# The transposed input of a routed feed-forward kernel, read from DRAM in whole blocks instead of strided rows

## The chip, the cores and the metric

The kernel runs on one core of a Trainium2 chip. The metric is the device time of one execution in microseconds. The profile is one execution recorded by the hardware profiler; its span runs from the first to the last instruction. TensorE is called PE (PEld are its weight loads), VectorE DVE, ScalarE ACT, GpSimd POOL and SyncE SP; SPq is SP issuing transfers.

## The reference

The input x is 32 sequences of 128 tokens with 128 floats. First comes a pooling with a mask per sequence, then a feed-forward layer of eight experts in which each expert picks its 512 best of the 4,096 tokens.

```python
attn_in = jnp.tanh(jnp.einsum('bsd,da->bsa', hidden, W1) + b1)
scores = jnp.einsum('bsa,a->bs', attn_in, v)
p = jax.nn.softmax(masked_scores, axis=-1)          # mask by prompt type: prefix, postfix or cloze
pooled = jnp.einsum('bjl,bld->bjd', p, hidden) / cnt[..., None]
...
scores = (jnp.tanh(xf @ gate_w.T) + 1.0) * 0.5
vals, idx = jax.lax.top_k(scores.T, k)              # k = 512 tokens for each of n = 8 experts
y = _layernorm(xf[flat_idx].reshape(k, n, d), ln_gamma, ln_beta)
h = jax.nn.gelu(jnp.einsum('knd,nfd->knf', y, fc1s) + b1s, approximate=True)
o = (jnp.einsum('knf,ndf->knd', h, fc2s) + b2s) * kept_w[:, :, None]
out = xf.at[flat_idx].add(o.reshape(k * n, d))
x = x + out                                         # xf is the pooled tensor
```

## The kernel before

Every engine has its own hand-written program, and semaphores join them. The order on an engine is the order in the code; no scheduler moves anything.

SP issues the loads in one queue: the parameters pf (L258, W1, gate weights and small vectors), then xT, the constants cb (L265), the first two quarters of x (tile xa, L267), the selector (L270), and the last two quarters of x. The tensor in_xT holds x transposed on the host, 128 features by 4,096 tokens of 4 bytes. It goes to the tile xTs, one feature per partition, in pieces of 512 tokens (G = 4 sequences of S = 128): seven whole pieces (L261) and the eighth in two halves (L263, L264), each with a semaphore of its own. Afterwards SP waits for small rows from ACT before it issues the expert weights w1t (L273) and w2t (L280), and later the results and a table of the pooled rows.

PE starts with ten warm-up matmuls on zeros (L719) that need no input. It then waits for pf and goes through the pieces. The function `hidden` (L727) multiplies W1 with a whole piece for pieces 0 to 3; `gate_logits(0)` (L742) uses the same four pieces again; `hidden_halves` (L735) takes pieces 4 to 7 in two halves of 256 tokens each; `scores` (L752) reduces the tanh values, which ACT forms at L384 for pieces 0 to 3 and at L387 for pieces 4 to 7. A float32 matmul shows as two weight loads and two passes.

From the scores on the steps depend on each other in one series: masked maxima on DVE, exponents on ACT (L410), pooling on PE (L820) with xa and the selector product (L808), a search for each expert's threshold between PE, DVE and ACT, and the writing of the chosen tokens' indices (idx, L627). POOL then gathers rows of the table by these indices (L341) and scatters results (L351), one indirect transfer for every 128 tokens, while PE runs the two layers of each expert.

xTs is also the memory of the expert outputs later (the name `o`), so its name stands in rows of the scatters.

Of the kernel before, what the change touches and what calls it, by code (L numbers as in the profile page):

```python
# [16 lines left out]
S = 128  # L17
D = 128
# [4 lines left out]
TOK = B * S  # L23
K = TOK // E
KT = K // P
G = 4
NG = B // G
# [39 lines left out]
H = 2  # L67


def build(nc, x, xT, params, codes, consts, selector, itok, fc1T, fc2T, b2s, out):  # L70
    table = nc.dram_tensor("gather_table", [TOK, RW2], F32, kind="Internal").ap()

    with ExitStack() as ctx:
        def sb(name, shape, dt=F32):
            return ctx.enter_context(nc.sbuf_tensor(name, shape, dt))

        def sem(name):
            return ctx.enter_context(nc.semaphore(name))
# [7 lines left out]
        xTs = sb("xTs", [P, TOK])  # L86
# [98 lines left out]
        xT_in = [sem(f"xT_in{g}") for g in range(NG)]  # L185
        xT_last = sem("xT_last")
# [69 lines left out]
        @blk.sync  # L256
        def _(sp):
            sp.dma_start(pf[:], params).then_inc(params_in, 16)  # L258
            n = G * S
            for g in range(NG - 1):  # L260
                sp.dma_start(xTs[:, g * n:(g + 1) * n], xT[:, g * n:(g + 1) * n]).then_inc(xT_in[g], 16)  # L261
            m = TOK - n // 2
            sp.dma_start(xTs[:, m - n // 2:m], xT[:, m - n // 2:m]).then_inc(xT_in[NG - 1], 16)  # L263
            sp.dma_start(xTs[:, m:], xT[:, m:]).then_inc(xT_last, 16)  # L264
            sp.dma_start(cb[:], consts).then_inc(consts_in, 16)  # L265
            for c in range(NC):
                sp.dma_start(xa[:, c * CB:(c + 1) * CB, X0:X0 + D],  # L267
                             x[c * CB:(c + 1) * CB].rearrange("b s d -> s b d")).then_inc(x_in[c], 16)
                if c == 1:
                    sp.dma_start(rows[0:3 * B, :], selector).then_inc(selector_in, 16)  # L270

            def load_fc1(e, u):
                sp.dma_start(w1t[:, u, :], fc1T[:, bass.ds(e * F, F)]).then_inc(w1_in[u], 16)  # L273

            out_t = out.rearrange("(b s) d -> s b d", s=S)
            table_t = table.rearrange("(b s) d -> s b d", s=S)
            sp.wait_ge(rows_in, 32)
            for u in range(2):
                load_fc1(u, u)
            sp.dma_start(w2t[:].rearrange("p e c d -> p (e c d)"), fc2T).then_inc(w2_in, 16)  # L280
            sp.dma_start(b2t[:].rearrange("p e d -> p (e d)"),
                         b2s.rearrange("(o e) d -> o (e d)", o=1).to_broadcast([P, E * D])).then_inc(b2_in, 16)
            for c in range(NC):
                sp.wait_ge(res_ready, 2 * (c + 1))
                sp.dma_start(out_t[:, c * CB:(c + 1) * CB, :], res[:, c * CB:(c + 1) * CB, :]).then_inc(res_out, 16)
                sp.dma_start(table_t[:, c * CB:(c + 1) * CB, RES0:], res[:, c * CB:(c + 1) * CB, :]).then_inc(res_out, 16)
            for c in range(NC):
                sp.wait_ge(rstd_ready, c + 1)
                sp.dma_start(table_t[:, c * CB:(c + 1) * CB, 0:XW], pg[:, c * CB:(c + 1) * CB, 0:XW]).then_inc(table_out, 16)
            with sp.Fori(0, E // 2 - 1, 1) as i:  # L290
                for u in range(2):
                    sp.wait_ge(fc1_mm, i * (2 * FC) + (u + 1) * FC)
                    load_fc1(i * 2 + u + 2, u)
            sp.wait_ge(scattered, 16 * KT * E)
# [737 lines left out]
```

## Time and profile before

| | |
|---|---|
| median of three runs | 168.93 us (168.13 to 171.21) |
| the profiled execution | 167.56 us |
| its span | 165.6 us |
| PE, DVE, ACT, POOL busy | 72%, 52%, 32%, 62% of the span |
| DMA packets | 25,915, of them 1,937 under 512 B and 22,545 under 2 KB |
| moved | 23.17 MB, 140 GB/s in the mean over the span |

The profiled execution is 1.96 us longer than its span, the time around the first and the last instruction. Times in a row count from the start of the span. The mean rate of 140 GB/s says little: the loads of the first 21 us and the gathers and scatters of the last 100 us are different stages. PE's busy time has modelled ends, so a busy PE may hide a short wait; a weight load runs beside a matmul and may wait without the matmul waiting.

### The profile page before, as it was taken

How to read it: one execution, taken by the hardware profiler on the slowest of the kernel's cores; microseconds unless marked ns; L12 is line 12 of the kernel's file. 1: busy time of each engine (PE TensorE's matmuls, PEld its weight loads, DVE VectorE, ACT ScalarE, POOL GpSimd, SP SyncE). 2: the span in 40 equal slices, each digit the busy share in tenths (PEclk: the TensorE clock that was granted, in tenths of full speed). 3: DMA queues.
4: the chain of work that ended last, by engine and by line, in shares of the span. 5: the costliest groups of instructions: out<-in, count | busy, mean ns of one | idle time of the engine just before them, and what ended most of it. 6: DMA issues, size and time to landing. Idle time of an engine off the chain costs nothing.

```text
span 165.6 us, 2454 instructions
## 1 busy us (share of the span) xinstructions
PE 119.0 (72%) x735; PEld 86.0 (52%) x740; DVE 85.7 (52%) x325; ACT 52.9 (32%) x143; POOL 102.6 (62%) x95
## 2 busy tenths in 40 slices
PE   7989799222228789897999999990893799907600
PEld 2253688111113377687959586760852758805500
DVE  1597278887887898769375452601520624213200
ACT  3033488388784000032041606050051042402200
POOL 4004068852304018777777887887878787878584
PEclk9999999965555895589999999999599699975985
DMA  2999949999999912335414454455335343434333
GB/s 87 362 336 251 259 122 407 326 299 281 287 218 196 184 26 66 99 99 166 117 62 145 88 95 86 108 71 127 42 32 162 32 64 54 35 79 37 29 32 32
DMA packets 25915, 23.17 MB, mean 140 GB/s; under 512 B 1937, under 2 KB 22545, under 8 KB 25681
## 3 DMA queue, kind: packets, MB, share of 16 engines
q1 hardware_dynamic: 19776, 16.46, 38.4%
q0 software_dynamic: 5696, 6.46, 22.6%
q10 hardware_dynamic: 432, 0.13, 0.3%
q8 instruction: 5, 0.08, 0.2%
q14 instruction: 6, 0.04, 0.1%
HBM read 14.47 MB, written 8.55 MB: 139 GB/s over the span
## 4 chain that ended last, share of the span: by engine, by line
POOL 39%; PE 19%; issue 19%; DVE 11%; DMA 5%; ACT 3%; ACTq 2%; DVEq 0%; POOLq 0%
POOL out L351 24%; POOL zg L341 15%; DMA zg<-gather_table,idx 3%; PE bank L719 3%; PE pair L820 3%; DMA out<-xTs,idx 2%; PE quad L727 2%; PE quad L820 2%; ACT junk L428 2%; PE pair L849 1%; DVE pick L564 1%; PE pair L846 1%; PE bank L918 1%; ACTq L433 1%; PE quad L735 1%
## 5 line engine op out<-in xcount | busy, mean ns | idle before, releaser
L351 POOL DMA_INDIRECT out<-xTs,idx x32 | 48.3, 1508 | 11.5 <-issue 8.8
L341 POOL DMA_INDIRECT zg<-gather_table,idx x32 | 32.6, 1019 | 18.7 <-DVE idx L627 9.3
L442 ACT ACTIVATE hT<-quad,pf 128x512 f32<-128x512 f32 x28 | 18.9, 688 | 67.2 <-PE quad L905 67.1
L918 PEld LDWEIGHTS bank<-w2t,hT 128*128 128x128 f32 x256 | 33.3, 206 | 3.1 <-issue 2.9
L918 PE MATMUL bank<-w2t,hT 128*128 128x128 f32 (+1 forms) x256 | 33.8, 289 | 0.0
L905 PE MATMUL quad<-yT,w1t 128*128 128x512 f32 (+1 forms) x80 | 31.9, 547 | 1.6 <-DVE yT L648 0.8
L640 DVE TENSOR_SCALAR zn<-zg 128x128 f32<-128x128 f32 x32 | 9.2, 362 | 29.2 <-DMA zg<-gather_table,idx 29.1
L905 PEld LDWEIGHTS quad<-yT,w1t 128*128 128x128 f32 x80 | 16.1, 214 | 12.1 <-issue 11.0
L891 PE MATMUL pair<-pf,zn 128*128 128x128 f32 x32 | 6.9, 338 | 14.7 <-DVE zn L640 14.7
L657 DVE TENSOR_TENSOR osum<-bank,b2t 128x256 f32<-128x256 f32 x16 | 6.8, 422 | 17.3 <-PE bank L918 17.3
L317 POOL TENSOR_TENSOR pg<-xa,pg 128x512 f32<-128x512 f32 x8 | 9.5, 1184 | 6.7 <-DVE pg L539 6.7
L879 PEld LDWEIGHTS pair<-hot_id,hot_b 128*32 128x32 f16 (+2 forms) x128 | 11.3, 163 | 2.8 <-DVE hot_id L615 2.8
L891 PEld LDWEIGHTS pair<-pf,zn 128*128 128x128 f32 x32 | 4.2, 164 | 16.1 <-DVE zn L640 15.8
L879 PE MATMUL pair<-hot_id,hot_b 128*32 128x16 f16 (+2 forms) x128 | 11.8, 250 | 1.0 <-DVE hot_id L615 1.0
L846 PE MATMUL pair<-cb 128*128 128x1 bf16 x12 | 2.2, 186 | 14.2 <-ACT junk L428 14.2
L551 DVE SCALAR_TENSOR_TENSOR junk<-ws,pf 128x256 bf16<-128x256 f32 x26 | 11.7, 485 | 0.7 <-issue 0.3
L846 PEld LDWEIGHTS pair<-cb 128*128 128x128 bf16 x12 | 1.2, 104 | 15.2 <-ACT junk L428 15.2
L648 DVE TENSOR_SCALAR yT<-pair,pf 128x512 f32<-128x512 f32 (+1 forms) x10 | 7.0, 701 | 3.0 <-PE pair L891 2.9
L719 PE MATMUL quad<-warm 128*128 128x512 bf16 x22 | 8.1, 501 | 0.6 <-issue 0.6
L327 POOL TENSOR_SCALAR var<-var 128x8 f32<-128x8 f32 x4 | 0.8, 205 | 11.8 <-ACT sq L433 11.8
L456 ACT ACTIVATE hT<-quad,pf 128x256 f32<-128x256 f32 x8 | 3.6, 474 | 13.4 <-PE quad L905 13.3
L433 ACT ACTIVATE sq<-pg 128x128 f32 x20 | 7.7, 386 | 0.0
(143 smaller groups left out, 167.7 us busy)
## 6 DMA issues: line engine op xcount, KB each, us to landing
gather_table<-pg SPq DMA_DIRECT2D x4, 552.0 KB, 10.1
xa<-in_x SPq DMA_DIRECT2D x4, 512.0 KB, 9.2
w1t<-in_fc1T SPq DMA_DIRECT2D x8, 256.0 KB, 2.9
w2t<-in_fc2T SPq DMA_DIRECT2D x1, 2048.0 KB, 9.0
out<-pg SPq DMA_DIRECT2D x4, 512.0 KB, 8.7
gather_table<-pg SPq DMA_DIRECT2D x4, 512.0 KB, 8.1
xTs<-in_xT SPq DMA_DIRECT2D x7, 256.0 KB, 5.3
hT<-in_selector SPq DMA_DIRECT2D x1, 768.0 KB, 11.1
```

Of the source, the lines that this page charges most:

```text
L317: pool.tensor_tensor(res[:, bs, :], xa[:, bs, X0:X0 + D], pg[:, bs, X0:X0 + D], ALU.add).then_inc(res_ready, 1)
L341: pool.indirect_dma_start(zg[:, e % RING, j, :], None, table, bass.IndirectOffsetOnAxis(ap=idx[:, e, j:j + 1], axis=0)).then_inc({0: gathe ...
L351: pool.indirect_dma_start(out, bass.IndirectOffsetOnAxis(ap=idx[:, e, j:j + 1], axis=0), o[:, e, j, :], None, compute_op=ALU.add if e else ...
L433: act.activation(sq[:, n % SQ, :], pg[:, bass.ds(i * per + (early + n), 1), X0:X0 + D], ACT.Square, bias=pg[:, bass.ds(i * per + (early + ...
L442: act.activation(hT[:, u, c, :], ps_f[c], ACT.Gelu_apprx_tanh, bias=pf[:, bass.ds(e * FC + (B1S_ + c), 1)]).then_inc(gelu_ready, 1)
L551: dve.scalar_tensor_tensor(junk[:, c, :], ws[:], state[:, u, 0:1], state[:, u, 4 + c:5 + c].to_broadcast([P, 2 * P]), ALU.subtract, ALU.is ...
L640: ins = dve.tensor_scalar(zn[:, u, j, :], zg[:, e % RING, j, X0:X0 + D], zg[:, e % RING, j, MEAN:MEAN + 1], zg[:, e % RING, j, ONE:ONE + 1 ...
L719: pe.matmul(into, warm[:, 0:P], warm[:], start=True, stop=True)
L879: mm = pe.matmul(ps_idx[r:r + n * BW, 0:n * AW], hot_b[:, e:e + n, :, t].rearrange("p e b -> p (e b)"), hot_id[:, e:e + n, :, t].rearrange ...
L891: mm = pe.transpose(ps_z[:, j * P:(j + 1) * P], zn[:, u, j, :], ident)
L905: mm = pe.matmul(ps_f[c][:, cs], w1t[:, u, c * P:(c + 1) * P], yT[:, u, cs], start=True, stop=True)
L918: mm = pe.matmul(ps_o[h][:, j * D:(j + 1) * D], hT[:, u, c, t * P:(t + 1) * P], w2t[:, bass.ds(e, 1), c, :].rearrange("p o d -> p (o d)"), ...
```

## The change

The host hands xT over in two tensors. The first, in_xT, holds seven blocks, each the transpose of 512 tokens (128 features by 512 tokens, 256 KB in one run of DRAM). The second, in_xT_end, holds two blocks of 128 features by 256 tokens (128 KB each). Each of SP's nine transfers reads one block. Before, each read 128 rows of 2 KB (1 KB for the halves) that lie 16 KB apart. The destination, the size, the semaphore and the place in the queue of each transfer are the same, and the instructions of all engines stand in the same order. The transposition was and is done by the host before the kernel starts.

```diff
-def build(nc, x, xT, params, codes, consts, selector, itok, fc1T, fc2T, b2s, out):
+def build(nc, x, xT, xT_end, params, codes, consts, selector, itok, fc1T, fc2T, b2s, out):
...
             n = G * S
             for g in range(NG - 1):
-                sp.dma_start(xTs[:, g * n:(g + 1) * n], xT[:, g * n:(g + 1) * n]).then_inc(xT_in[g], 16)
+                sp.dma_start(xTs[:, g * n:(g + 1) * n], xT[g]).then_inc(xT_in[g], 16)
             m = TOK - n // 2
-            sp.dma_start(xTs[:, m - n // 2:m], xT[:, m - n // 2:m]).then_inc(xT_in[NG - 1], 16)
-            sp.dma_start(xTs[:, m:], xT[:, m:]).then_inc(xT_last, 16)
+            sp.dma_start(xTs[:, m - n // 2:m], xT_end[0]).then_inc(xT_in[NG - 1], 16)
+            sp.dma_start(xTs[:, m:], xT_end[1]).then_inc(xT_last, 16)
...
-        "xT": np.ascontiguousarray(x.reshape(TOK, D).T),
+        "xT": np.ascontiguousarray(x.reshape(NG, G * S, D)[:NG - 1].transpose(0, 2, 1)),
+        "xT_end": np.ascontiguousarray(x.reshape(2 * NG, G * S // 2, D)[2 * NG - 2:].transpose(0, 2, 1)),
```

## Rows read from the trace of the kernel before

**Rows 1.** The chain that ended last, its shares of the span by line

```profile
POOL out L351 24%; POOL zg L341 15%; DMA zg<-gather_table,idx 3%; PE bank L719 3%; PE pair L820 3%; DMA out<-xTs,idx 2%; PE quad L727 2%; PE quad L820 2%; ACT junk L428 2%; PE pair L849 1%; DVE pick L564 1%; PE pair L846 1%; PE bank L918 1%; ACTq L433 1%; PE quad L735 1%
```

**Rows 2.** Pieces of that chain up to 13 us: start us, us, what

```profile
1.18 4.45 PE bank L719 x10
...
5.64 2.87 PE quad L727 x7
...
11.46 0.47 ACT hid L387
```

**Rows 3.** PE's weight loads in time: start us, us, line [idle before <-releaser]

```profile
4.14 0.15 PEld L719 LDWEIGHTS bank<-warm 128*128 128x128 bf16 x1 [0.28 <-issue]
4.57 0.15 PEld L719 LDWEIGHTS bank<-warm 128*128 128x128 bf16 x1 [0.28 <-issue]
5.61 0.18 PEld L727 LDWEIGHTS quad<-xTs,pf 128*32 128x32 f32 x2 [0.88 <-issue]
6.53 0.18 PEld L727 LDWEIGHTS quad<-xTs,pf 128*32 128x32 f32 x2 [0.74 <-DMA xTs<-in_xT]
7.21 0.14 PEld L727 LDWEIGHTS quad<-xTs,pf 128*32 128x32 f32 x2 [0.50 <-DMA xTs<-in_xT]
7.89 0.11 PEld L727 LDWEIGHTS quad<-xTs,pf 128*32 128x32 f32 x1 [0.54 <-DMA xTs<-in_xT]
...
8.57 0.11 PEld L735 LDWEIGHTS quad<-xTs,pf 128*32 128x32 f32 x1
```

**Rows 4.** Stretches: length, busy us of PE, PEld, DVE, ACT, POOL, PEclk, DMA, GB/s

```profile
4.00:10.50 6.50, 6.49 (x36) 2.56 (x37) 4.45 (x16) 0.69 (x1) 0.00 (x0) 1.00 1.04 363
10.50:13.50 3.00, 2.40 (x28) 1.47 (x23) 2.62 (x4) 0.84 (x2) 0.08 (x1) 1.00 1.25 310
13.50:17.50 4.00, 2.96 (x21) 1.19 (x17) 2.36 (x7) 1.77 (x4) 1.86 (x5) 1.00 1.01 216
```

**Rows 5.** Transfers as SP issues them, in time

```profile
1.19 3.51 SPq L261 DMA_DIRECT2D xTs<-in_xT  x7
...
5.25 0.61 SPq L264 DMA_DIRECT2D xTs<-in_xT  x1
...
7.65 3.13 SPq L270 DMA_DIRECT2D hT<-in_selector  x1
```

**Rows 6.** From issue to landing, lines L261 (seven pieces) and L264

```profile
DMA to landing us min/median/max: 4.3/5.3/5.7
...
DMA to landing us min/median/max: 5.4/5.4/5.4
```

**Rows 7.** PE's weight loads, the last of the hidden layer

```profile
10.77 0.12 PEld L735 LDWEIGHTS quad<-xTs,pf 128*32 128x32 f32 x2
```

**Rows 8.** Single half microseconds, columns as in rows 4

```profile
6.50:7.00 0.50, 0.50 (x3) 0.18 (x2) 0.23 (x2) 0.00 (x0) 0.00 (x0) 1.00 1.03 311
...
7.50:8.00 0.50, 0.50 (x6) 0.11 (x7) 0.43 (x3) 0.00 (x0) 0.00 (x0) 1.00 1.09 418
...
21.50:22.00 0.50, 0.50 (x5) 0.50 (x5) 0.50 (x1) 0.36 (x1) 0.00 (x0) 1.00 0.00 0
...
25.00:25.50 0.50, 0.50 (x5) 0.36 (x4) 0.36 (x2) 0.50 (x3) 0.31 (x2) 1.00 1.57 496
```

**Rows 9.** Transfers of the page: KB each, median us from issue to landing

```profile
w1t<-in_fc1T SPq DMA_DIRECT2D x8, 256.0 KB, 2.9
...
hT<-in_selector SPq DMA_DIRECT2D x1, 768.0 KB, 11.1
```

**Rows 10.** PE's matmuls in time, the last of the warm-up

```profile
5.00 0.63 PE L719 MATMUL bank<-warm 128*128 128x512 bf16 x1
```

**Rows 11.** PE's matmuls in time, the first that reads the selector

```profile
22.38 0.38 PE L808 MATMUL bank<-hT,parts 98*128 98x512 bf16 x1
```

**Rows 12.** The chain, its first gather

```profile
61.60 1.55 POOL zg L341
```

## The prediction, made before the changed kernel was run

> **What bounds the kernel now.** I read the chain of waits first. Its two largest lines are on POOL, the scatters L351 with 24% of the span and the gathers L341 with 15% [rows 1]; the first gather starts at 61.60 us [rows 12]. Nothing of xT is left to load then, so the change can act only on what comes before: on when PE may use the pieces of xT, and through that on when the first expert's indices are ready. Of the stretch before 13 us the chain holds PE without a break from 1.18 us on: ten warm-up matmuls to 5.63, seven passes of the hidden layer in 2.87 us, and then gate logits, halves and scores to 11.46, where ACT takes over with its tanh L387 [rows 2]. No transfer of xT stands in that chain.
>
> The weight loads say something else at first sight: those of L727 waited three times for a transfer of xT, 0.74, 0.50 and 0.54 us. They start at 6.53, 7.21 and 7.89, and the first load of L735, which needs the next piece, at 8.57 [rows 3]. The step is 0.68 us each time, so these are the landings of pieces 1 to 4, at 262,144 B in 0.68 us, 385 GB/s. But a weight load runs ahead of the matmul that uses it. The matmuls themselves were not held up: PE was busy for 6.49 of the 6.50 us from 4.0 to 10.5 [rows 4], and its seven passes of L727 took 0.41 us each [rows 2], 0.82 us for the two passes of a piece. A piece lands each 0.68 us and is worked off in 0.82 us, so the transfers run ahead. Piece 3 is in by 7.89; its first pass is the seventh, about 5.64 + 6 x 0.41 = 8.1 us. The last half piece is issued at 5.25 us [rows 5] and takes 5.4 us to land [rows 6], so it is in at 10.65. The last weight loads of L735 start at 10.77 [rows 7]. Slack of the transfers over PE is thus 0.2 us at piece 3 and 0.12 us at the last half: little, but on the side on which faster transfers buy nothing. That busy time is partly modelled, which is why the other reading is kept below as a rival.
>
> **The change part by part.** Removed: the reads of 128 rows of 2 KB at a pitch of 16 KB (4096 floats) for each of seven pieces, and of rows of 1 KB for the two halves. Added: the same rows, read from one block of 256 KB or 128 KB. The queue's instructions, their number, their order, semaphores and destinations stay. In SBUF each partition still takes a run of 2 KB (or 1 KB), so nothing in the code makes the pieces fewer or longer on that side. What can alter is the rate at which the same pieces come.
>
> First term, the rate. Over 4.0 to 10.5 us the 16 DMA engines moved 363 GB/s at a busy share of 1.04 [rows 4], and single half microseconds of the stretch in which the pieces land lie between 311 and 418 GB/s [rows 8]. A gain is bounded from above by the fastest half microsecond near it, 418, and at the far end by 496 GB/s at 25.0 us, when loads and stores run together [rows 8]. A loss is bounded by what other blocks that are contiguous in DRAM did: the selector, 768 KB as 96 rows of 8 KB, comes mostly between 13.5 and 17.5 us, where the rate is 216 GB/s [rows 4]; it is issued before the last two loads of xa, and 4.0 us at 216 GB/s is 864 KB, about its size. I take 418, because it belongs to the same destination and the same row length: 262,144 B then takes 0.63 us, 0.05 less per piece.
>
> There is a second hint that the pitch costs little. The weight tiles w1t are also 128 rows of 2 KB at a pitch of 16 KB, and with little else in the queues they land 2.9 us after issue [rows 9], against 4.3 us for the quickest piece of xT [rows 6].
>
> Second term, what of it lies on the path. Piece 0: its weight load starts at 5.61, 0.88 us idle after the last one of the warm-up at 4.57; those stand 0.43 us apart [rows 3], so the last warm-up matmul, which starts at 5.00 [rows 10], should be through at 5.43. Piece 0 lands no earlier than 1.19 + 4.3 = 5.49 us [rows 5, 6]. If it came sooner, PE could start up to 5.63 - 5.43 = 0.2 us earlier; at the rate taken it comes 0.05 us sooner. Pieces 1 to 7: 0, covered by PE's passes. If that cover were gone, all eight would count: 8 x 0.05 = 0.4 us, and at 496 GB/s, 0.53 us a piece, 8 x 0.15 = 1.2 us.
>
> Third term, the loads behind xT on the same queue: the constants, xa and the selector come up to 0.4 us sooner. The selector is in at 7.65 + 11.1 = 18.75 us [rows 5, 9], its first reader L808 starts at 22.38 [rows 11], and the DMA engines have nothing to do at 21.5 [rows 8]. Nobody on PE waits for them: 0.
>
> Fourth, does a shift at 11 us arrive at the end? The first gather follows on the first expert's indices [rows 12]. Everything from the scores to there is one series of dependent steps, so a shift passes through unchanged.
>
> Sum: 0.05 (piece 0) + 0 + 0 = 0.05 us less, with ends at 0 and 0.2. The profiled execution is 167.56 us, 165.6 of it span; it becomes 167.5. The median of the three runs before, 168.93, is 1.37 above the profiled one, and I set the sum against it: 168.88, and 168.8 as the time, a little toward the first rival.
>
> The Trainium skill, "Perfetto Trace Analysis", section "Contiguity and DMAs", says that contiguity matters for a transfer only within one SBUF partition's line; these lines stay as they are, and by that the sum would be 0 and the time 168.93. No row here tests it on one tensor, which the trace after will.
>
> **The rivals.** 1. The transfers do pace PE, and the modelled ends hide it. For it: the loads at 6.53, 7.21, 7.89 and 8.57 follow the landings one by one [rows 3], and the last half is in only 0.12 us before its use. Against it: 0.82 us of passes per piece against 0.68, and a chain without a DMA step. Time: 168.93 - 0.4 = 168.5, and 167.7 at the far bound. A rule gives this more room. In "DMA: Bandwidth & Descriptors", section "Latency and other measured facts", the Trainium skill has loads slowed where the rows in DRAM stand a large power of two apart, measured from 512 KiB upward; 16 KB is far below, and the 385 GB/s and the w1t rows speak against a heavy loss here.
>
> 2. The change moves no transfer at all: same rows, same engines, same rate, and 0.68 us stays 0.68. For it: the unchanged SBUF side, and the w1t landing. Time: 168.93.
>
> 3. Slower: reads packed into one block of 256 KB collide in DRAM more than reads spread over 2 MB. For it: the contiguous selector at 216 GB/s beside xT's 363. Against it: the selector covers 96 partitions rather than 128, in rows four times as long, so it differs in more than where its rows lie. Price: xT is 2,097,152 B, 5.78 us at 363 GB/s. At 310 GB/s, as between 10.5 and 13.5 us [rows 4], it is 6.76 us, 1.0 more, 0.9 after the slack of 0.12: 169.8. At 216 it is 9.71 us, 3.9 more, 3.8 after the slack: 172.7. It decides as soon as the last half lands after 10.77; 2% (3.4 us) is passed below 2,097,152 B / (5.78 + 3.5 us) = 226 GB/s.
>
> **How the numbers follow.** Forecast 0.45, rival 1 0.15, rival 2 0.27, rival 3 0.11 (0.04 of it beyond 2%), and 0.02 for a gain beyond 2% that I can't place. The range takes in rival 1's far bound, 167.7, and the mild price of rival 3, 169.8; two of the three runs lie 0.8 us apart without any change, half of which goes on either end: 167.3 to 170.2. A measurement of this kernel tells about 2% from no change. Faster by that 0.02, within it 0.93, slower 0.05.
>
> **What the profile after would show.** Step one right: weight loads of L727 and L735 for pieces 1 to 4 start 0.60 to 0.68 us apart, the count of DMA packets stays near 25,915. Step two right: seven passes of L727 still take about 2.87 us, and ACT's L387 starts at 11.3 to 11.5. Rival 1: L387 starts 0.3 us or more earlier, by as much as the landings. Rival 3: weight loads more than 0.82 us apart, and PE idle before L727 or L735 on a transfer of xT. I would be wrong if the new tensors' place in DRAM altered other loads, or if packets of another size showed up in the count.

## The result, and the profile after

The changed kernel takes 169.72 us in the median of 22 runs (168.19 to 170.52), the kernel before, run beside it, 168.22 us in 22 runs. The ratio is 1.0096, 95% interval 1.0077 to 1.0115: a loss of 1.6 us, clear of the noise, where the prediction had a gain of 0.1. It lies within 2% and within the range that was given, but on the other side of no change.

The profiled execution after has 169.36 us and a span of 167.4. The pieces of its chain of waits that answer to [rows 2] and [rows 12] (start us, us, what):

```profile
1.19 5.24 DMA xTs<-in_xT
6.43 0.14 issue
6.57 2.86 PE quad L727 x7
...
12.38 0.46 ACT hid L387
...
53.26 10.22 DMA gather_table<-pg
63.48 0.29 issue
63.78 1.54 POOL zg L341
```

The warm-up matmuls have gone from the chain. In their place stands the first transfer of xT, from its issue at 1.19 us to 6.43. The seven passes of L727 take 2.86 us as before, 2.87, but start 0.93 us later, and ACT's tanh L387 with them, 0.92 us. PE's own row has the wait, 1.62 us for the first piece, where the row before has none:

```profile
6.57 2.86 PE L727 MATMUL quad<-xTs,pf 128*32 128x512 f32 x7 [1.62 <-DMA xTs<-in_xT]
```

The time from issue to landing of the seven pieces, 4.3/5.3/5.7 us in [rows 6], is now 0.9 to 1.0 us longer:

```profile
DMA to landing us min/median/max: 5.2/6.2/6.7
```

The weight loads, against [rows 3]:

```profile
4.13 0.31 PEld L719 LDWEIGHTS bank<-warm 128*128 128x128 bf16 x2 [0.26 <-issue]
6.53 0.14 PEld L727 LDWEIGHTS quad<-xTs,pf 128*32 128x32 f32 x2 [2.09 <-issue]
7.33 0.14 PEld L727 LDWEIGHTS quad<-xTs,pf 128*32 128x32 f32 x2 [0.66 <-DMA xTs<-in_xT]
8.12 0.14 PEld L727 LDWEIGHTS quad<-xTs,pf 128*32 128x32 f32 x2 [0.65 <-DMA xTs<-in_xT]
8.80 0.11 PEld L727 LDWEIGHTS quad<-xTs,pf 128*32 128x32 f32 x1 [0.55 <-DMA xTs<-in_xT]
...
9.48 0.11 PEld L735 LDWEIGHTS quad<-xTs,pf 128*32 128x32 f32 x1
```

Piece 0 is used at 6.53 in place of 5.61. From there the pieces follow at 0.80, 0.79, 0.68 and 0.68 us, under the 0.82 us that PE needs for one. From the first pass to the tanh PE takes 5.81 us, 5.82 before. So the loss at the tanh is made before the first piece is in. Two stretches of the kernel before (columns as in [rows 4]; the last two are the busy share of the DMA engines and GB/s):

```profile
2.00:5.00 3.00, 3.00 (x9) 1.06 (x7) 0.00 (x0) 1.49 (x2) 0.67 (x3) 1.00 0.60 209
6.00:9.50 3.50, 3.50 (x22) 1.21 (x21) 2.78 (x9) 0.46 (x1) 0.00 (x0) 1.00 1.05 372
```

And the same two of the changed kernel:

```profile
2.00:5.00 3.00, 2.94 (x9) 0.93 (x7) 0.00 (x0) 1.49 (x2) 0.67 (x3) 1.00 0.42 117
6.00:9.50 3.50, 2.94 (x14) 0.80 (x16) 2.66 (x15) 0.00 (x0) 0.00 (x0) 1.00 1.06 400
```

Later, from 6 to 9.5 us, the kernel with blocks moves more, 400 GB/s against 372; this counts all loads, and the pieces themselves come no closer together than the 0.68 us of before. In the start, from 2 to 5 us, it moves 117 in place of 209. And it isn't xT alone that comes late: the first instruction of DVE that needs the two loads of the 32 prompt types, which ACT issues at 0.74 and 1.19 us and which the change doesn't touch, waits longer. Before:

```profile
5.27 0.18 DVE L477 TENSOR_SCALAR ty<-ty_i 128x32 f32<-128x32 int32 x1 [3.54 <-DMA tc_i<-in_itok]
```

After:

```profile
6.27 0.18 DVE L477 TENSOR_SCALAR ty<-ty_i 128x32 f32<-128x32 int32 x1 [4.54 <-DMA tc_i<-in_itok]
```

The count of packets is 25,914, as in the all-strided kernel below, so the transfers weren't cut into more or fewer packets.

Of the 1.8 us of span, 0.92 are there at L387. From L387 to the first gather before took 50.14 us (61.60 - 11.46), after 51.40: in this execution the last store of the table, 10.22 us in the chain, landed after the indices were ready and held the gather. The rest of the program is 0.4 us shorter (103.6 against 104.0). Whether the part of the table belongs to the change is taken up below.

### The profile page after: what moved, and what is told of

The parts are those of the page before. It is cut to its first block, busy times and chain, and to the rows that moved or that the text cites. A ratio compares the mean times of both kernels' runs of the same rounds, so it can differ in the third digit from the quotient of the medians.

```text
span 167.4 us, 2454 instructions
## 1 busy us (share of the span) xinstructions
PE 122.8 (73%) x735; PEld 89.6 (53%) x740; DVE 86.2 (51%) x325; ACT 52.9 (32%) x143; POOL 101.7 (61%) x95
## 2 busy tenths in 40 slices
DMA packets 25914, 23.17 MB, mean 138 GB/s; under 512 B 1936, under 2 KB 22544, under 8 KB 25680
## 4 chain that ended last, share of the span: by engine, by line
PE 36%; POOL 23%; DMA 15%; issue 12%; DVE 7%; ACT 4%; ACTq 2%; DVEq 0%; SPq 0%; POOLq 0%
POOL out L351 16%; PE quad L905 10%; PE bank L918 9%; DMA gather_table<-pg 6%; POOL zg L341 6%; DMA zg<-gather_table,idx 3%; DMA xTs<-in_xT 3%; PE pair L820 2%; PE pair L879 2%; PE pair L891 2%; DMA out<-xTs,idx 2%; PE quad L727 2%; PE quad L820 2%; ACT junk L428 2%; PE pair L849 1%
## 5 line engine op out<-in xcount | busy, mean ns | idle before, releaser
L341 POOL DMA_INDIRECT zg<-gather_table,idx x32 | 31.8, 993 | 20.0 <-DMA gather_table<-pg 10.5
L918 PEld LDWEIGHTS bank<-w2t,hT 128*128 128x128 f32 x256 | 35.2, 216 | 3.2 <-issue 2.9
L905 PE MATMUL quad<-yT,w1t 128*128 128x512 f32 (+1 forms) x80 | 34.9, 589 | 1.6 <-DVE yT L648 0.8
L918 PE MATMUL bank<-w2t,hT 128*128 128x128 f32 (+1 forms) x256 | 35.7, 300 | 0.0
L905 PEld LDWEIGHTS quad<-yT,w1t 128*128 128x128 f32 x80 | 17.9, 236 | 13.0 <-issue 11.5
L306 POOL CAST parts<-sm 32x128 bf16<-32x128 f32 x1 | 0.5, 463 | 11.7 <-DVE sm L511 11.7
```

The source lines that it names most:

```text
L341: pool.indirect_dma_start(zg[:, e % RING, j, :], None, table, bass.IndirectOffsetOnAxis(ap=idx[:, e, j:j + 1], axis=0)).then_inc({0: gathe ...
L905: mm = pe.matmul(ps_f[c][:, cs], w1t[:, u, c * P:(c + 1) * P], yT[:, u, cs], start=True, stop=True)
L918: mm = pe.matmul(ps_o[h][:, j * D:(j + 1) * D], hT[:, u, c, t * P:(t + 1) * P], w2t[:, bass.ds(e, 1), c, :].rearrange("p o d -> p (o d)"), ...
```

## The experiments

Three theories at first. A: the first block read at the start is slow to get going. B: the tensors lie elsewhere in DRAM now, and that alone matters. C: each block costs a little. Four kernels hold both layouts, the old tensor in_xT and the new blocks (in_xTb, in_xT_end), and differ only in which one each transfer reads. BLOCKS stands for the list of pieces read as blocks.

```diff
-                sp.dma_start(xTs[:, g * n:(g + 1) * n], xT[:, g * n:(g + 1) * n]).then_inc(xT_in[g], 16)
+                src = xTb[g] if g in BLOCKS else xT[:, g * n:(g + 1) * n]
+                sp.dma_start(xTs[:, g * n:(g + 1) * n], src).then_inc(xT_in[g], 16)
...
```

**All strided** (BLOCKS is empty, the halves strided).

> Both layouts of xT lie in DRAM (the old tensor and the two new ones, 2 MB more in all); all nine transfers read the old, strided one. Theory A (the first block read at the start is slow to get going): as the kernel before, ratio 1.000, first weight load of L727 at 5.6 us. Theory B (the tensors' places in DRAM matter, not how xT is read): as the changed kernel or otherwise off, ratio near 1.010, first weight load near 6.5 us. Theory C (every block costs a little): ratio 1.000.

Ratio 0.9997 (0.9967 to 1.0027). B falls: the new tensors alone, and 2 MB more, cost nothing that shows.

**All blocks** (BLOCKS 0 to 6, and the halves).

> Same three tensors in DRAM, all nine transfers read blocks. Theory A: ratio 1.010, first weight load of L727 at 6.5 us. Theory B: the same time as the all-strided kernel with the same tensors, whatever that is. Theory C: ratio 1.010.

Ratio 1.0081 (1.0046 to 1.0116), with the same tensors in DRAM. The chain has the same form as after:

```profile
1.19 5.74 DMA xTs<-in_xTb
6.93 0.14 issue
7.07 2.85 PE quad L728 x7
...
12.87 0.46 ACT hid L388
```

Lines are one higher in these kernels: L388 is the tanh L387. The first gather starts at 63.00, 50.13 us after that tanh as in the kernel before, so in this execution the whole loss is in the start: 1.41 us at the tanh, beside 1.4 us by the ratio of many runs.

**Only piece 0 strided** (BLOCKS 1 to 6, and the halves).

> Same three tensors, only piece 0 is read strided, the others as blocks. Theory A: ratio 0.995 to 1.000, first weight load of L727 at 5.6 us, and the next pieces 0.65 us apart. Theory B: as the all-strided kernel. Theory C: ratio 1.009.

Ratio 1.0008 (0.998 to 1.0037). C falls: eight of the nine transfers read blocks, and the interval allows a loss of 0.4% at most, where C had 1.009. A had piece 0 land as before, and in the profiled execution it didn't: the first weight load came at 6.28, so the blocks behind piece 0 may press on it. The tanh of that execution came at 12.98, later than in the changed kernel, as PE was slower too: the first six passes of L728 took 3.29 us, 0.55 each in place of 0.41, at a granted clock of 1.00. Why isn't shown, and this profile and the ratio don't agree on the size of the loss.

**Only piece 0 a block** (BLOCKS 0, the halves strided).

> Same three tensors, only piece 0 is read as a block, the others strided. Theory A: ratio 1.010, first weight load at 6.5 us. Theory B: as the all-strided kernel. Theory C: ratio 1.001.

Ratio 1.0056 (1.0021 to 1.0092), first weight load at 6.16 and the tanh at 11.99, each 0.5 us later than before. One block at the head is enough for a loss, by the middle of the interval more than half of the 0.8 to 1.0% with all blocks. A's 1.010 and 6.5 us are missed.

What of a block is it? M: its reads crowd into 256 KB of DRAM while everything starts. K: a source that is one run is cut and issued differently.

**Padding of 256 B behind each row**, so that a block isn't one run any more.

```diff
-                sp.dma_start(xTs[:, g * n:(g + 1) * n], xT[g]).then_inc(xT_in[g], 16)
+                sp.dma_start(xTs[:, g * n:(g + 1) * n], xT[g][:, 0:n]).then_inc(xT_in[g], 16)
...
```

> As the changed kernel, but every row of a block is followed by 256 B of padding (1,152 B between rows of the halves' blocks), so the block is not contiguous and yet as compact. Theory M (the first reads crowd into a small part of DRAM while everything starts): as the changed kernel, ratio 1.006 to 1.010, first weight load of L727 at 6.2 to 7.0 us. Theory K (a source that is one run is cut and issued differently): as the kernel before, ratio 1.000, first weight load near 5.6 us.

Ratio 1.0067 (1.0037 to 1.0098), first weight load:

```profile
6.95 0.14 PEld L727 LDWEIGHTS quad<-xTs,pf 128*32 128x32 f32 x2 [2.23 <-issue]
```

K falls: rows 2,304 B apart are not contiguous, and as slow as a block within the intervals.

**Rows 4 KB apart** (the same edit, more padding).

> As the changed kernel, but rows 4 KB apart, each block spread over 512 KB. Theory M: between the two kernels, ratio 1.002 to 1.008, first weight load at 5.7 to 6.5 us. Theory K: ratio 1.000, first weight load near 5.6 us.

Ratio 0.9999 (0.9965 to 1.0033), first weight load:

```profile
5.92 0.14 PEld L727 LDWEIGHTS quad<-xTs,pf 128*32 128x32 f32 x2 [1.22 <-DMA pf<-in_params]
```

The row names pf as what the weight load waited for; in the chain it is the first piece of xT, which landed at 5.81 us. M expected a ratio in between, and no loss shows, though the interval reaches into M's range. In the profiled execution the start does lie between: the weight load is 0.3 us later than before, as M had it, the tanh 0.2 (11.66), and from 2 to 5 us the rate is 162 GB/s. So most of the loss goes between 2,304 B and 4 KB, or 288 and 512 KB for a piece; whether in one step isn't shown.

**The parameters spread** (the kernel before; pf, 188.5 KB in one run, read from rows 16 KB apart).

```diff
-            sp.dma_start(pf[:], params).then_inc(params_in, 16)
+            sp.dma_start(pf[:], params[:, 0:PF]).then_inc(params_in, 16)
...
```

> The kernel before, with the parameters pf read from rows 16 KB apart (the host pads them to 4,096 floats) in place of one run. Theory M: the small loads and piece 0 land sooner, first weight load of L727 at 5.0 to 5.5 us; the time falls by at most 0.2 us, since the warm-up ends at 5.43: ratio 0.998 to 1.000. Theory K: pf itself lands sooner by some tenths and piece 0 with it, same bound. If neither holds, pf lands 3.8 us after issue as before, ratio 1.000.

Ratio 0.9993 (0.9965 to 1.0021). pf lands 3.9 us after issue (3.8 before), the first weight load is at 5.82. M's expectation of a sooner start failed: not every compact load at the start is held up by being compact.

**The same with the changed kernel.**

> The changed kernel with the parameters spread in the same way. Theory M: part of the loss goes, since the start is less crowded, ratio 1.002 to 1.008. Theory K: the loss of the pieces of xT stays, less what pf gains, ratio 1.005 to 1.009.

Ratio 1.0077 (1.0047 to 1.0108), which lies in the ranges of both and tells nothing between them; the parameters' layout doesn't cure the loss.

Last: is a block slow by itself, or only beside the other first loads?

**SP waits for the parameters before the first piece**, with the strided tensor and with blocks.

```diff
+            sp.wait_ge(params_in, 16)
             for g in range(NG - 1):
```

> The kernel before, with SP waiting until the parameters have landed before it issues the first piece of xT. The start is about 3.4 us later (issue near 4.6 in place of 1.19), part of which the quicker landing gives back: ratio 1.010 to 1.020. Piece 0 lands L us after its issue; it is the measure for the next kernel. The small loads of ACT's queue land as before (tc_i 4.0 to 4.1 us).

> The changed kernel with the same wait. Theory P (a block is slow only while the other first loads run beside it): tc_i and pf land as in the kernel before, and piece 0 lands within 0.2 us of the strided kernel with the wait; equal times of the two. Theory Q (a block of 256 KB is slow when it is the first one read, whatever runs beside it): tc_i and pf as in the kernel before, but piece 0 lands 0.5 us or more later than in the strided kernel with the wait, and the time is 0.5% longer.

Ratios 1.0128 (1.0081 to 1.0175) strided and 1.0134 (1.0095 to 1.0174) as blocks, of four runs each: no difference shows, as P has it, but intervals this wide could hide Q's 0.5%. Time from issue to landing of the seven pieces (minimum, median, maximum), strided:

```profile
DMA to landing us min/median/max: 3.1/4.4/6.2
```

As blocks:

```profile
DMA to landing us min/median/max: 2.6/4.7/5.3
```

The quickest piece, the first of the queue, lands 0.5 us sooner as a block. In both kernels pf lands after 3.3 us (3.8 before, 4.1 after) and the 128 B of tc_i after 3.2 us (4.1 before, 5.1 after): strided pieces delay the small loads too, blocks delay them more. The issue came at 4.09 us, sooner than expected, as pf landed sooner. P's word that they land "as in the kernel before" was wrong in this, and so were its 0.2 us for piece 0, as the block came 0.5 sooner. Q had it 0.5 later and falls by this landing, in one execution of each kernel. The later pieces came unevenly in both (a wait of 1.91 us for piece 2 as a block), so these profiles don't show equal rates.

**The weights w1t as blocks** (the kernel before, from 22 us on).

```diff
-                sp.dma_start(w1t[:, u, :], fc1T[:, bass.ds(e * F, F)]).then_inc(w1_in[u], 16)
+                sp.dma_start(w1t[:, u, :], fc1T[bass.ds(e, 1), :, :].rearrange("o p f -> p (o f)")).then_inc(w1_in[u], 16)
...
```

> The kernel before, with the weights w1t, eight transfers of 128 rows of 2 KB at 16 KB pitch, read from blocks of 256 KB instead, from 22 us on and never at the start. If a block is slow by itself: landing 3.5 us or more after issue (2.9 before). If only at the start: 2.9 us as before. The time doesn't hang on it: ratio 1.000 either way.

Ratio 0.998 (0.9952 to 1.0008). The eight landings:

```profile
DMA to landing us min/median/max: 2.5/2.8/4.8
```

Against 2.9 in [rows 9]. A block of the same shape and size lands no later there.

**Pieces 0 to 2 strided, 3 to 7 as blocks.**

> As the kernel with only piece 0 strided, but pieces 0 to 2 strided and 3 to 7 as blocks. If blocks hurt only while the start is going on, piece 0 lands as in the kernel before (first weight load at 5.6 us) and later pieces flow at 400 GB/s; PE is the bound there, so the ratio is 0.998 to 1.001. If the place in the queue doesn't matter, five of eight pieces cost five eighths of the loss: ratio 1.005 to 1.006.

Ratio 0.9999 (0.9965 to 1.0032). Its first weight loads:

```profile
5.57 0.18 PEld L728 LDWEIGHTS quad<-xTs,pf 128*32 128x32 f32 x2 [0.85 <-issue]
6.92 0.14 PEld L728 LDWEIGHTS quad<-xTs,pf 128*32 128x32 f32 x2 [1.16 <-DMA xTs<-in_xT]
```

The stretch after the start:

```profile
6.00:9.50 3.50, 3.50 (x17) 0.93 (x17) 2.28 (x9) 0.02 (x1) 0.00 (x0) 1.00 1.05 395
```

Piece 0 is in time and the loads come at 395 GB/s, yet nothing is gained. In this execution piece 1 was late (a wait of 1.16 us), and the tanh came at 11.90, 0.44 later than before. PE counts as busy for all of the 3.50 us, but seven passes took 3.32 us in place of 2.87, so this modelled busy time hides a wait. The ratio shows no such loss. No experiment points to a version that beats the kernel before.

Ten kernels ordered by the first weight load of their profiled execution. The ratios are of many runs, the rest of one execution each.

| kernel | first weight load, us | tanh L387, us | GB/s from 2 to 5 us | ratio |
|---|---|---|---|---|
| 0 to 2 strided | 5.57 | 11.90 | 199 | 0.9999 |
| before | 5.61 | 11.46 | 209 | 1 |
| all strided | 5.70 | 11.66 | 198 | 0.9997 |
| parameters spread | 5.82 | 11.54 | 195 | 0.9993 |
| rows 4 KB apart | 5.92 | 11.66 | 162 | 0.9999 |
| only piece 0 a block | 6.16 | 11.99 | 142 | 1.0056 |
| only piece 0 strided | 6.28 | 12.98 | 181 | 1.0008 |
| changed kernel | 6.53 | 12.38 | 117 | 1.0096 |
| rows 2,304 B apart | 6.95 | 12.79 | 109 | 1.0067 |
| all blocks | 7.04 | 12.87 | 99 | 1.0081 |

With the first three pieces strided, or with rows 4 KB apart, the load starts at 5.57 to 5.92 and the ratio stays at 1.000; with compact pieces throughout it starts at 6.53 to 7.04 and the ratio is 1.007 to 1.010. By and large the rate of the start falls as the load comes later. The kernel with only piece 0 strided is the exception: late in its profile, near 1.000 by its ratio.

## Why the prediction was wrong

**What bounds the kernel**: right. PE's passes take 0.82 us a piece before and after, and once piece 0 is in, the transfers run ahead: from the first pass to the tanh it is 5.82 us before, 5.81 after and 5.80 with all blocks, at 372, 400 and 401 GB/s. Rival 1, by which a faster rate shortens this stretch, falls.

**First term, the rate**: too high, and taken from the wrong stretch. The rate did rise once the pieces flowed (418 taken, 400 measured), but no piece came in the 0.63 us that were worked out from it: the loads of pieces 1 to 4 start 0.79, 0.68 and 0.68 us apart, where 0.60 to 0.68 was the sign. And the rate was used for the start, where it was 209 before and 117 after. The trace of before showed that low start, and the prediction left it out.

**Second term, piece 0**: this is the step that failed. "At the rate taken it comes 0.05 us sooner" became 0.92 us later in the profiled execution, with a bound set at a gain of 0.2 and none at a loss. The quickest landing, taken at 4.3 us after issue, was 5.2. Before, the end of the warm-up (5.43) and the landing of piece 0 (5.49) nearly met by the prediction's own sums, so PE had little slack there: with only piece 0 as a block the load came 0.55 us later and the tanh 0.53.

**Third term**, the loads behind xT: no engine waits for them in the trace before or after, as said. **Fourth term**: right. The way from tanh to first gather is 50.13 us in the all-strided, the all-blocks and the first-block kernel and 50.14 before, so a shift in the start arrives whole, unless something later adds to it: the late store of the table here, a lower granted clock in the last section.

**Rival 3**, reads that collide in one block, had the direction right and the place wrong. It priced a slower rate over all of xT and let it decide at the last half; the rate went up once the pieces flowed, and the slow part was the start alone. Of its two signs PE's wait before L727 came, and loads more than 0.82 us apart didn't. Its mild price, 169.8, is near the 169.72 by accident. Rival 2, that nothing changes, is out as well. The chance of slower, 0.05, is 0.01 more than the part of rival 3 beyond 2% that it stands for.

What the experiments show is that compact pieces at the head of the queue delay the first piece and cost the time (only piece 0 a block; rows 2,304 B against 4 KB apart). What isn't settled is why, and what their reads collide with, if they do. That it takes the start, with the other first loads under way, is likely but not shown: with the wait no difference in time shows, within wide intervals, and w1t as blocks landed no later. That parts of DRAM are shared by rows close together would fit, but no run here shows one, and the spread parameters gave nothing. Whether the changed kernel loses more (1.6 us) than the all-blocks one (1.4) is open too; the intervals overlap. The late store of the table accounts for 1.26 us of the one profiled execution. It is absent in the all-blocks one, which loses nearly as much, and present in that of w1t as blocks (first gather 51.38 us after the tanh), which has strided pieces and a ratio of 0.998, so it isn't needed for the result.

The Trainium skill's sentence in "Perfetto Trace Analysis", section "Contiguity and DMAs", by which only contiguity within a partition's line counts, agrees with the runs as far as contiguity goes: 2,304 B between rows is as slow as one run. But with the same lines in SBUF, rows 2 KB and 4 KB apart differ by about 1% of the kernel, so a sum of 0 from that sentence was wrong here. The Trainium skill's row on pitches of large powers of two, in "DMA: Bandwidth & Descriptors", section "Latency and other measured facts", was measured from 512 KiB upward, and no run here has such a pitch. At 16 KB the loads from 6 to 9.5 us ran at 372 GB/s against 400 with blocks, a small difference that did not decide the time.

## What to carry to other kernels

Read the rate of a load from the stretch in which that load runs: the first microseconds have a rate of their own, and a layout that is faster in the flow can be slower there. Where the first load ends just as the engine is ready for it, a delay of that load delays the engine, so bound a loss there as well as a gain. If a tensor is re-laid for its transfers, try the first pieces and the rest apart.

## What the runs showed of the hardware that was not expected

A single transfer of 128 B (tc_i) landed 3.2, 4.1 or 5.1 us after its issue, according to what another queue had issued beside it: nothing of xT (both kernels with the wait), strided pieces (the kernel before), or blocks (the changed kernel).

PE's granted clock can fall in the pooling stage and cost as much as the change. In the execution with rows 4 KB apart it was 0.50 for two microseconds (the third column from the end), the lower of PE's two levels, 1.2 GHz, with 10 matmuls in place of 17:

```profile
19.00:21.00 2.00, 2.00 (x10) 1.17 (x10) 1.07 (x4) 0.00 (x0) 0.00 (x0) 0.50 0.97 233
```

The same stretch of the kernel before, at 2.4 GHz:

```profile
19.00:21.00 2.00, 2.00 (x17) 1.46 (x17) 1.33 (x6) 1.17 (x4) 0.71 (x1) 1.00 1.07 257
```

That execution reached its first gather 51.70 us after the tanh in place of 50.14, though its ratio over many runs is 0.9999. So did the one with rows 2,304 B apart, 51.70 us, at a granted clock of 0.59 in these two microseconds. Just before, from 16 to 18 us at 1.00, PE was busy for 1.11 us with rows 4 KB apart and for 1.10 us in the kernel before, so what it did there doesn't tell the two apart.
